# Audio tower on eight cores: one bias strip, row-paired float32 matmuls, a new order of the work on every engine

## The diff under test

- The bias comes as one strip of [124, 372] in two transfers, is used directly (reversed view, sign in the operation), and is first waited for by `scores_out(0)`; `relative_bias` is gone.
- A row's two tiles lie in partitions 0 to 63 and 64 to 127 (`zT`, `kk`), so that the matmuls of `keys_values`, `scores`, `gate` and `w1` contract over 64 partitions each and are issued in pairs, one on each half of TensorE's rows, into different banks. One transpose per row takes the place of two.
- The first layer is plain float32, one matmul per product; the splits of weights, of gate weights and of x are gone. Products of the steps of one row share a bank in twos.
- `attend` gives both the centred product and the one multiplied by the layer norm's gain (128 columns for 64), and `gain` is gone from VectorE.
- `hid` is no longer reused from step to step. The six additions `add_products` and the first `add_last` move from POOL to VectorE, the expert sums of rows 0 to 2 are turned back by plain transposes and their two halves added in `finish`, the stores are split over two queues.
- All lists, the placement in banks and the idle matmuls (`warm`) are new. The steps stay 1, 2, 1 rows.

```diff
--- before.py
+++ after.py
-FULL_RATE = 256
-NW = [max(n, FULL_RATE) for n in N]
 CA = C + 1
 PAIRS = E // 2
 SLOTS = 2 * PAIRS
-W1_CHUNKS = 8
-W1_COLS = E * HID // W1_CHUNKS
+W1_LOADS = 2
 LN_EPS, BN_EPS = 1e-5, 1e-3
 LARGEST = 3.0e38
 LN_IN, LN_ATTN, LN_FFN = range(3)
+HANKEL = SEQ + (NJ - 1) * T
+HANKEL_ROWS = 112
...
+def in_bank(step):
+    return 2 if STEP_ROWS[step] == 1 else 1
...
-                sp.dma_start(out_rows[b], o_sb[b][:]).then_inc(s_out, 16)
...
-            def load_hankel(j):
...
+                sp.dma_start(out_rows[b][0:HANKEL_ROWS], o_sb[b][0:HANKEL_ROWS]).then_inc(s_out, 16)
             sp.dma_start(chan[:], by_chan).then_inc(s_chan, 16)
-            for b in range(NB):
...
+            load_x(0)
+            load_x(1)
+            load_x(2)
+            sp.dma_start(rowp[:], by_row_in.partition_broadcast(128)).then_inc(s_row, 16)
+            load_x(3)
+            for i, (lo, hi) in enumerate([(0, HANKEL_ROWS), (HANKEL_ROWS, T)]):
+                first = table_rev[TABLE - 1 - 2 * MID + lo:TABLE - 2 * MID + lo]
+                sp.dma_start(hankel[lo:hi, :], bass.AP(tensor=first.tensor, offset=first.offset,
+                                                       ap=[[1, hi - lo], [1, HANKEL]])).then_inc(s_hank[i], 16)
+            for i in range(W1_LOADS):
+                pairs = slice(i * PAIRS // W1_LOADS, (i + 1) * PAIRS // W1_LOADS)
+                for e2 in range(2):
+                    src = w1T.rearrange("c (r e n) -> e c r n", r=PAIRS, e=2)[e2][:, pairs, :]
+                    dst = w1_sb[C * e2:C * e2 + C, :, :].rearrange("p (r k) n -> p r (k n)", k=2)[:, pairs, :]
+                    sp.dma_start(dst, src).then_inc(s_w1[i], 16)
...
+            combine_broadcast(0); combine_broadcast(1); combine_broadcast(2); store(0); store(2); store(1); store(3)
...
                 ps = free(f"zT{b}", warm)
                 pe.wait_ge(s_z, b + 1)
-                for j in range(NJ):
...
-            def keys(b, warm=0):
...
-            def values(b, warm=0):
...
+                fills(nc.tensor.transpose(ps[:, 0:T], z[b][:].rearrange("p j c -> p (j c)"), id_sb[0:T, 0:T]), f"zT{b}")
+            def keys_values(b, warm=0):
+                banks = [free(f"kv{b}_{j}", warm if j == 0 else 0) for j in range(NJ)]
+                wait_drained(pe, "kkW")
                 pe.wait_ge(s_vw, 1)
                 wait_drained(pe, f"zT{b}")
                 for j in range(NJ):
-                    last = nc.tensor.matmul(ps[0:T, j * C:(j + 1) * C], zT[:, b, j * T:(j + 1) * T], vW[:],
...
-            def scores(i, warm=0):
...
+                    nc.tensor.matmul(banks[j][:, 0:T], kkW[half_rows(j), :], zT[b][half_rows(j), :], start=True, stop=True)
+                for j in range(NJ):
+                    fills(nc.tensor.matmul(banks[j][0:T, 128:256], zT[b][half_rows(j), :],
+                                           vW[half_rows(j), :, :].rearrange("p i c -> p (i c)"),
+                                           start=True, stop=True), f"kv{b}_{j}")
+            def scores(b, warm=0):
+                banks = [free(f"s{NJ * b + j}", warm if j == 0 else 0) for j in range(NJ)]
+                pe.wait_ge(s_kk, b + 1)
+                for j in range(NJ):
+                    fills(nc.tensor.matmul(banks[j][0:T, 0:SEQ], zT[b][half_rows(j), :], kk[b][half_rows(j), :],
+                                           start=True, stop=True), f"s{NJ * b + j}")
...
-                        last = nc.tensor.matmul(ps[0:T, j * C:(j + 1) * C], pT[b][:, k, j * T:(j + 1) * T],
+                        last = nc.tensor.matmul(ps[0:T, 2 * j * C:2 * (j + 1) * C], pT[b][:, k, j * T:(j + 1) * T],
                                                 v[b][:, k, :], start=(k == 0), stop=(k == NJ - 1))
...
                 ps = free(f"xT{b}", warm)
-                pe.wait_ge(s_wg, 1)
...
+                pe.wait_ge(s_xn, b + 1)
+                for j in range(NJ):
+                    last = nc.tensor.transpose(ps[:, j * T:(j + 1) * T], xn[b][:, j, :, :].rearrange("p i c -> p (i c)"),
+                                               id_sb[0:T, 0:T])
                 fills(last, f"xT{b}")
             def gate(s, warm=0):
-                ps = free(f"gate{s}", warm)
-                pe.wait_ge(s_wg, 3)
+                banks = [free(f"gate{s}_{j}", warm if j == 0 else 0) for j in range(NJ)]
                 for b in ROWS_OF[s]:
                     wait_drained(pe, f"xT{b}")
-                for t in range(NT[s]):
-                    last = nc.tensor.matmul(ps[0:T, t * 2 * E:(t + 1) * 2 * E], xT[s][:, t * T:(t + 1) * T], wg_sb[:],
-                                            start=True, stop=True)
-                fills(last, f"gate{s}")
+                for bb in range(STEP_ROWS[s]):
+                    for j in range(NJ):
+                        t = NJ * bb + j
+                        last = nc.tensor.matmul(banks[j][0:T, bb * E:(bb + 1) * E], xT[s][half_rows(j), t * T:(t + 1) * T],
+                                                wg_raw[half_rows(j), :], start=True, stop=True)
+                        if bb == STEP_ROWS[s] - 1:
+                            fills(last, f"gate{s}_{j}")
...
-            def w1(n):
...
+            def w1(m, warm=0):
+                s, first = m // SLOTS, m % SLOTS
+                for e2 in range(2):
+                    free(f"w1_{2 * m + e2}", warm if e2 == 0 else 0)
+                pe.wait_ge(s_w1[first * W1_LOADS // SLOTS], 32)
                 for b in ROWS_OF[s]:
                     wait_drained(pe, f"xT{b}")
-                nc.tensor.matmul(ps[:, 0:NW[s]], w1_hi[:, col:col + 128], xT[s][:], start=True, stop=False)
...
-            def second_layer(name, m, cols):
...
+                for slot in range(first, first + in_bank(s)):
+                    for e2 in range(2):
+                        name, cols = first_layer(s, slot, e2)
+                        last = nc.tensor.matmul(product(name)[:, cols], w1_sb[half_rows(e2), slot, :],
+                                                xT[s][half_rows(e2), :], start=True, stop=True)
+                        if slot == first + in_bank(s) - 1:
+                            fills(last, name)
+            def second_layer(name, s, pair, cols, warm):
+                ps = free(name, warm)
                 pe.wait_ge(s_w2, 16)
-                for e2 in range(2):
...
-            def w2(m):
...
-            def w2_last(i):
...
-            def out_first(b):
...
-            def out_all(b):
...
+            def out_all(b, warm=0):
+                ps = free(f"out{b}", warm)
+                pe.wait_ge(s_total[b], 1)
+                for j in range(NJ):
+                    last = nc.tensor.transpose(ps[0:T, 2 * C * j:2 * C * (j + 1)], total[b][:, j * T:(j + 1) * T], id_sb)
...
-            keep_busy(psum[USE["conv0"][0]], 21)
+            keep_busy(psum[USE["inv"][0]], 24)
             pe.wait_ge(s_const, 1)
-            pe.wait_ge(s_zones, 1)
             pe.wait_ge(s_part, 16)
             pe.wait_ge(s_chan, 16)
-            inv_rows(); conv(0); shift(0); qkv_weights(); conv(1); shift(1); attn_weights(); conv(2); shift(2)
...
+            inv_rows(); conv(0, warm=1); shift(0); qkv_weights(warm=1); conv(1); shift(1); attn_weights(warm=3)
+            value_weights(); conv(2, warm=1); shift(2); z_T(0, warm=7); conv(3, warm=1); shift(3); z_T(1)
+            keys_values(0); keys_values(1); scores(0); z_T(2, warm=2); scores(1); keys_values(2); z_T(3); prob_T(0)
+            prob_T(1); scores(2); attend(0); prob_T(2); prob_T(3); prob_T(4, warm=2); keys_values(3); attend(1)
+            prob_T(5); scores(3); attend(2, warm=1); prob_T(6, warm=2); x_T(0); prob_T(7, warm=1); gate(0)
+            attend(3); w1(2); w1(0); w1(4); x_T(1); w2(1); x_T(2); w1(6); w1(11); w1(13); gate(1); w1(12); x_T(3)
+            comb_T(0); w2(0); w1(9); gate(2); w1(18); w1(22); comb_T(1); w1(10); w1(20); w2_last(0); w2(5); w2(2)
+            comb_T(2); w1(14); w1(16); w1(8); w1(15); out_all(0); w2(4); w2_last(1); w2(9); w2(6); w2(8); w2_last(2)
+            w2(10); w2_last(3); out_all(2); out_all(1); out_first(3); out_last(3)
...
-            def w1_high(c):
-                act.wait_ge(s_w1, 32)
-                cols = slice(c * W1_COLS, (c + 1) * W1_COLS)
-                nc.scalar.activation(w1_hi[:, cols], w1_raw[:, cols], ACT.Copy).then_inc(s_w1h, 1)
...
+                wait_drained(act, f"cT{s}")
+                act.dma_start(c_dram[s].rearrange("e (t n) -> (e t) n", t=NT[s]), cT[s][:]).then_inc(s_cw[s], 16)
...
-            def w1_low(c):
...
-            bn_powers(); residual(0); power(LN_IN, 0); residual(1); residual(2); power(LN_IN, 1); residual(3)
...
+            bn_powers(); power(LN_IN, 0); residual(0); power(LN_IN, 1); residual(1); residual(2); power(LN_IN, 2)
+            residual(3); power(LN_IN, 3); power(LN_ATTN, 0); power(LN_FFN, 0); power(LN_ATTN, 1); power(LN_ATTN, 2)
```

(125 more changed lines are left out.)

441 lines of the change are left out of this document (185 added, 256 removed).

## The computation

```python
h = tok(x)            # sign(x) conv sign(kernel), 3 taps, 128 -> 64 channels, 250 -> 248 positions, then batch norm
n = layernorm(h)
a = layernorm(n) * ln1_g + ln1_b
q, k, v = split(a @ qkv_w + qkv_b)
p = softmax(q @ k.T + rel_bias) * scale          # rel_bias[i, j] = bias_table[j - i + 511], 248 x 248
h = h + layernorm(p @ v @ proj_w + proj_b) * ln2_g + ln2_b
x = layernorm(h)
gate = x @ Wg.T + bg                             # 8 experts, the best 2, softmax over the 2
h = h + sum_e combine[e] * (relu(x @ W1[e].T + b1[e]) @ W2[e].T + b2[e])    # 64 -> 256 -> 64
```

## Baseline

| | before |
|---|---|
| median of 3 runs | 88.68 us (88.27 to 88.95) |
| the profiled execution's time | 88.68 us |
| its span on the slowest core (core 7; the cores 81.7 to 86.5) | 86.5 us |
| PE / PEld busy | 73.9 / 56.0 us |
| DVE / ACT / POOL busy | 46.4 / 36.2 / 24.4 us |
| chain that ended last | PE 73%, DMA 17% (all of it the load of `hankel`) |

### One profiled run, no edit

How to read it: one execution, slowest core, us unless ns; L and a number is a source line. 1 busy time by engine, 2 the same in 40 slices (tenths; PEclk the granted TensorE clock), 3 DMA queues, 4 the chain that set the end, 5 groups by cost and what they waited for, 6 DMA issues and landing times.

```text
span 86.5 us, 1514 instructions; the slowest of 8 cores (81.7 to 86.5 us)
## 1 busy us (share of the span) xinstructions
PE 73.9 (85%) x411; PEld 56.0 (65%) x411; DVE 46.4 (54%) x232; ACT 36.2 (42%) x100; POOL 24.4 (28%) x41
## 2 busy tenths in 40 slices
PE   6989960007999999999999999999999999999920
PEld 4758820005878889888998675975468436985710
DVE  4188000059250135569565793898857437894710
ACT  4212030006465847934447257799128500880000
POOL 2030051006840126738042311301215038600500
PEclk9998555555555555555555699999999999999999
DMA  0969999732100000000000000063099024100021
GB/s 6 252 116 86 150 185 127 135 83 64 61 0 8 0 0 0 4 0 0 0 0 0 8 0 0 7 144 91 11 253 204 21 72 163 28 1 0 0 52 43
DMA packets 4341, 5.13 MB, mean 59 GB/s; under 512 B 1465, under 2 KB 4078, under 8 KB 4206
## 3 DMA queue, kind: packets, MB, share of 16 engines
q1 hardware_dynamic: 4190, 4.83, 28.1%
q10 hardware_dynamic: 144, 0.21, 0.7%
HBM read 4.76 MB, written 0.29 MB: 58 GB/s over the span
## 4 chain that ended last, share of the span: by engine, by line
PE 73%; DMA 17%; SPq 3%; DVE 2%; issue 1%; DVEq 0%
PE bank L460 17%; DMA hankel<-in_table_rev 17%; PE bank L446 10%; PE bank L447 9%; PE bank L387 8%; PE bank L405 7%; PE bank L394 4%; PE bank L372 4%; PE bank L379 3%; PE bank L365 2%; PE bank L315 2%; SPq L268 2%; PE bank L489 2%; PE bank L415 1%; PE bank L425 1%
## 5 line engine op out<-in xcount | busy, mean ns | idle before, releaser
L596 ACT ACTIVATE hid<-bank,part 128x248 f32<-128x248 f32 (+1 forms) x32 | 16.0, 539 | 8.7 <-PE bank L447 8.3
L460 PE MATMUL bank<-hid,w_sb 128*64 128x248 f32 (+1 forms) x104 | 15.6, 438 | 0.0
L446 PE MATMUL bank<-xT,w_hi 128*128 128x256 f32 (+1 forms) x48 | 15.6, 347 | 0.0
L447 PE MATMUL bank<-xT,w_lo 128*128 128x256 f32 (+1 forms) x48 | 14.8, 330 | 0.0
L621 POOL TENSOR_TENSOR rstd<-vin,half 124x2 f32<-124x2 f32 x12 | 8.3, 702 | 16.2 <-DVE vin L770 12.3
L460 PEld LDWEIGHTS bank<-hid,w_sb 128*64 128x64 f32 x104 | 6.7, 139 | 6.5 <-issue 3.6
L446 PEld LDWEIGHTS bank<-xT,w_hi 128*128 128x128 f32 x48 | 9.7, 203 | 1.2 <-issue 0.4
L447 PEld LDWEIGHTS bank<-xT,w_lo 128*128 128x128 f32 x48 | 9.8, 204 | 0.4
L903 DVE TENSOR_SCALAR hid<-bank,part 128x248 f32<-128x248 f32 (+1 forms) x16 | 8.7, 554 | 1.9 <-PE bank L447 1.9
L365 PE MATMUL bank<-part,z 124*64 124x124 f32 x8 | 2.5, 414 | 7.1 <-DVE z L782 7.1
L315 PE MATMUL bank<-const-bfloat16-1.0 128*128 128x256 bf16 x32 | 7.3, 408 | 1.3 <-PEq L995 0.8
(11 more groups left out here) (104 smaller groups left out, 118.5 us busy)
## 6 DMA issues: line engine op xcount, KB each, us to landing
w_raw<-in_w1T SPq DMA_DIRECT2D x2, 512.0 KB, 12.9
cbc<-c_dram SPq DMA_DIRECT2D x8, 124.0 KB, 3.1
cbc<-c_dram SPq DMA_DIRECT2D x4, 248.0 KB, 4.5
w_sb<-in_w2T SPq DMA_DIRECT2D x1, 512.0 KB, 15.9
x_in<-in_x SPq DMA_DIRECT2D x4, 125.0 KB, 4.5
out<-o SPq DMA_DIRECT2D x4, 62.0 KB
hankel<-in_table_rev SPq DMA_DIRECT2D x2, 120.1 KB
part<-in_by_part ACTq DMA_DIRECT2D x1, 206.0 KB, 3.4
```

What stands on the lines that cost most here:

```text
L446: nc.tensor.matmul(ps[:, 0:NW[s]], w1_hi[:, col:col + 128], xT[s][:], start=True, stop=False)
L447: fills(nc.tensor.matmul(ps[:, 0:NW[s]], w1_lo[:, col:col + 128], xT[s][:], start=False, stop=True), f"w1_{n}")
L460: last = nc.tensor.matmul(ps[C * e2:C * e2 + C, 0:cols.stop - cols.start], w2_sb[:, 2 * pair + e2, k, :], hid[2 * slot + e2][:, cols], sta ...
L596: drains(nc.scalar.activation(hid[2 * slot + e2][:, 0:N[s]], product(f"w1_{n}")[:, 0:N[s]], ACT.Relu, bias=b1_sb[:, 2 * expert + k:2 * exp ...
```

## Forecast, written ahead of the run

Bound by VectorE's wait for the bias load, then TensorE, then mostly stores. Attention from 13 us, experts from 34 us, span 68 us; 2 us between span and time and 2 us for waits gave 72 us, range 67 to 79.

## Measured

The kernel now needs 25.0% less time.

The kernel after took 66.83 us (median of 12 runs), the kernel before 88.59 us; the ratio is 0.7504 (95% interval 0.7434 to 0.7574). Some executions of either kernel take some per cent longer, with a lower granted clock on one half of the chip's cores, and the ratio leaves them out. The profiled execution took 66.18 us, with a span of 64.4 us on its slowest core; all cores lie within 61.8 to 64.4 us.

A forecast was written before the change was run, and what follows sets the result against it.

The forecast's parts named there:

- The start of the attention: Ahead of the attention: bias load out of the first layer norm's way, matmuls from about 13 instead of 20 us.
- The clock in the attention: In the attention: TensorE at half clock as before; an early return would gain more than 6 us, by an unstated amount.
- The saving of the pairs in the attention: In the attention: row pairs halve keys, values and scores, about 4.5 instead of 6 us a row, 6 us over four.
- The strongest way to the other side: In the experts: half clock stays because TensorE has holes; 28 us become 56, time about 98 us; no separate chance given.
- The other way that the prediction named: In the experts: row pairs don't overlap, first layer 27 instead of 14 us, time near 88 us; no separate chance given.
- The experts' length: In the experts: hardly shrinks, both layers about 28 us for four rows at full clock, starting near 34 us.
- The end: After the experts: last 4.2 us of the kernel before mostly stores; the new span was to end near 68 us.

The follow-up runs named there:

- early start: Kernel before with the bias strip and the other waits ahead of its attention moved out of the way, without row pairs: 82.22 us, ratio 0.9217.

## Review

### Why the prediction was wrong

Forecast were 72 us (67 to 79); 66.83 us came, just below the range. The direction was right; one term was far off, and another partly hid it. The spans of the profiled executions are 86.5 us before and 64.4 us after, 22.1 us apart; the forecast span was 68 us, and 2 us more for waits.

- **The start of the attention.** Forecast from about 13 instead of 20 us, for a gain of 6 to 7 us; measured 12.5 instead of 19.9 us. The size was right, but the reason named, the bias load, was only the last of three waits. With the bias strip alone in the old kernel the time was 87.03 us against 89.39 us; when the load of the row parameters, the layer norm's powers and the splits of the weights were moved too, it was 82.22 us against 89.2 us.
- **The clock in the attention: the step that failed.** The prediction took the half clock over into the new attention, which it placed between 13 and 34 us, 21 us in all, with an "or more if the clock comes back early" that it gave no price. The attention took 13.4 us at a granted clock of 1.00. **The full clock in the attention is the main cause of the measured gain.** Between the cuts of the stages the attention went from 27.1 us at clock 0.50 to 13.4 us at 1.00; counted by work, since some of the experts' matmuls lay inside the 27.1 us, it is some 11 of the 22.1 us, in which the pairs' overlap is contained with about 2 us. What the clock is worth shows where nearly nothing else differs. In one execution of the old kernel with its early start, the core with a mean clock of 0.973 took 69.4 us and the one with 0.789 took 81.3 us. The new kernel without row pairs in the attention took 68.68 us with its idle matmuls and 79.86 us without them, 11.2 us more, and in the latter the clock was at 0.50 until 26 us or later on all eight cores; taking out the idle matmuls alone, with the pairs in place, cost nothing (65.88 us), as the clock was back by 17 us.
- **The saving of the pairs in the attention.** Forecast were 6 us, at half clock: four rows of some 4.5 instead of 6 us. At the full clock that was granted the overlap is worth about 2 us (68.68 against 66.83 us). Four rows of 4.5 us are 18 us, and the sum left 21 us for them without naming the other 3.
- **The strongest way to the other side.** It was the half clock staying through the experts, "because TensorE now has holes". It did not come: in the kernel after the experts ran at 1.00 throughout, with 32.83 of 34.3 us busy. Holes were not what went with a low clock in the attention either: TensorE's records had none at all where the clock stayed low, in the old attention (19.00 of 19.00 us from 26 to 45 us) as in the new one without pairs and idle matmuls (8.00 of 8.00 us from 17 to 25 us). A busy TensorE was no sign of a full clock, nor were small holes a sign of a low one.
- **The row pairs overlap.** Right: with the first layer's pairs undone the kernel took 79.31 us, and twelve matmuls took 5.21 for 2.71 us. The other way that the prediction named, no overlap and about 88 us, did not come; its extra 13 us for the first layer were close to the 12.5 us measured. The overlap only pays back the change from float32r halves to plain float32: at full clock a product of one row took two matmuls of 0.12 us, 0.24 us in all, before, and takes 0.23 us now (2.71 us for twelve).
- **The experts' length, a term too small.** The prediction said that the experts hardly shrink, and yet its sum left 30 us for them (34 to 64 us), where the kernel before had 35.7 us. They took 34.3 us. TensorE was busy for 32.83 of these: the two layers' groups add up to 29.7 us where 28 were forecast, and the transposes, gates and last sums to some 5 us where the sum left about 2 for them and all waits (the groups overlap a little). One wait of 1.2 us, for VectorE behind the broadcast of the gate's coefficients, is TensorE's longest idle time there. So the attention was 7.6 us better than forecast and the experts 4.3 us worse. That the time came as near as 0.2 us to the range is owed to these two misses in opposite directions, and is luck.
- **The end.** From the last addition it took 3.5 us before and 4.2 us after; splitting the stores over two queues shows no gain.

What stays open: which other part of the new kernel (the attend of 128 columns, one transpose for two, the order) helps the clock. Without pairs but with idle matmuls it held on most cores of the new kernel, while in the old one, with the bias strip, idle matmuls did not save the slowest core. No run took these apart, and none gave the old kernel both its early start and the idle matmuls. Nor does a run show why the pairs raise the clock.

### What to carry to other kernels

Read the granted clock of each stage and of every core before adding up TensorE's time: here one stage at half clock, with TensorE busy throughout, held some 11 of 22 us, and the slowest of eight cores decided. Half-array matmuls placed side by side on the two row halves cost half (2.71 for 5.21 us) and in the new kernel brought the clock back as well; idle matmuls alone did not do it on all cores of the old one (87.02 us). When a load is moved off a path, look for the next one that lands just ahead of the same point, in the lists of all engines.

### What the runs showed of the hardware

- The clock fell near 8 to 11 us and then went different ways in one and the same program, by core: back by 17 us for good (one core), back by 17 us and lost again between 26 and 30 us for some 7 us (three), or back only between 38 and 44 us (four). This is one execution of the old kernel with the early start, with spans of 69.4 to 81.3 us. The Trainium skill ("TensorE: Matmul & The Clock Gate", What's actually happening) describes a clock gate that is released by activity of TensorE. The trace agrees that there are two levels, 0.50 and 1.00, but the busy share of the profile did not tell them apart: over the same 8.00 us of the new kernel without idle matmuls it was 8.00 us at 0.50 without the row pairs and 7.84 us at 1.00 with them.
- The granted clock of a core can be misrecorded. In the profiled execution of the kernel before, core 1 has 1.00 throughout, but its scores took as long as those of core 7, at 0.50. From the page of core 1, then of core 7 (mean ns after the comma):

```profile
L387 PE MATMUL bank<-kk,zT 65*124 65x248 f32 x16 | 7.6, 628 | 0.0
```

```profile
L387 PE MATMUL bank<-kk,zT 65*124 65x248 f32 x16 | 7.5, 624 | 0.0
```

  So a clock is to be checked against a matmul's duration. The Trainium skill ("TensorE: Matmul & The Clock Gate", Seeing it yourself) warns that the records of the clock gate are not always reliable, and this pair agrees.
- The bias strip's 112-partition piece (162.8 KB) landed 7.6 us after its issue; the piece of 124 partitions and 120.1 KB in the kernel before had taken 14.33 us. The Trainium skill ("DMA: Bandwidth & Descriptors", Why a DMA increments its semaphore by 16 and not by 1) says that a transfer runs on the largest number of DMA engines up to 16 that divides its slowest dimension: by it, as an estimate, 16 for 112 rows and 4 for 124. The two landings agree in direction; other loads also changed between them, and no run separates the two.
